# A GNN and mixture-of-experts network on one core: bias additions wait for the normalisation, and the start is put in another order

## The chip, the cores and the metric

The kernel runs on one NeuronCore of a Trainium2 chip, as one launch. The core has a matrix engine (PE in the profile), a vector engine (DVE), an activation engine (ACT), GpSimd (POOL) and a sync engine whose queue issues the transfers (SP). Each engine works through its own queue in order, and they wait for each other by semaphores. The metric is the device time of one execution in microseconds (us); less is better.

## The reference, cut to what matters

The input is x, 625 nodes of 256 values, and 20,000 edges (src, dst) sorted by dst. The network is two blocks, each with a graph part, a "mix" part and a mixture of experts. Only the first block's beginning is touched by the change:

```python
def _layernorm(x, axis=-1, eps=1e-05):
    m = jnp.mean(x, axis=axis, keepdims=True)
    v = jnp.var(x, axis=axis, keepdims=True)
    return (x - m) / jnp.sqrt(v + eps)

def gat_layer(x, src, dst, W, a_s, a_d, b):      # three of them, batchnorm and relu between
    h = x @ W
    e = jax.nn.leaky_relu((h @ a_s)[src] + (h @ a_d)[dst], 0.2)
    ...                                          # softmax over the edges of each dst, then a sum
    return out + b

def _forward(x, ...):                            # _L0_mix_ref, DEPTH = 4
    for i in range(DEPTH):
        h = _layernorm(x, ln1_g[i], ln1_b[i])
        x = x + _linear_attn(h, Wq[i], Wk[i], Wv[i], Wo[i], bo[i])
        h = _layernorm(x, ln2_g[i], ln2_b[i])
        x = x + (jax.nn.gelu(h @ W1[i] + b1[i], approximate=False) @ W2[i] + b2[i])
    return x

xn = _layernorm(x, axis=-1)
x = x + _L0_gnn_ref(xn, src, dst, ...) + _L0_mix_ref(xn[None], ...)[0]
x = x + _L0_ffn_ref(_layernorm(x, axis=-1)[None], ...)[0]
...
```

The mix part's first layer therefore normalises twice in a row: x to xn, and xn again (with gain and bias) for its attention.

## The kernel before

The 625 nodes are padded to 640, five tiles (NT) of 128 partitions by 256 columns (`x_res`, `x_mix`, `normed`). Everything is written by hand as one queue for each engine (`block.sync`, `gpsimd`, `scalar`, `vector`, `tensor`), and the order of the code is the order on the engine.

**A normalisation.** `normalise` (line 754) takes the statistics on DVE (lines 759 and 762), waits while POOL makes the reciprocal deviation `rstd` with an addition and a power (`norm`, lines 405 and 406), and then runs five `tensor_scalar` instructions on DVE (line 766), one for each tile. PE then turns the result (`turn_norm`, ten transposes, line 1258), after `keep_warm` has put some matmuls without use (line 1264) ahead of its wait. DVE and ACT each copy one half out of PSUM with gain and bias (`normT_half`, lines 777 and 524), and the projections begin (`product`, line 1252).

**Bias additions.** For each of the four layers POOL adds a bias row to `x_mix`, once ahead of the attention (line 451) and once ahead of the feed-forward part (line 458); the sum `x_bias` is read by DVE much later, in `residual` (line 933). In the last layer three more additions of the same size follow on POOL (lines 463 to 465). POOL's queue holds each addition directly behind the `norm` of the same normalisation, and no wait stands between the two but for `x_updated`, which has long come.

**The edges.** Five blocks of 128 dst nodes are counted with one-hot matrices (`count_block`: DVE line 833, ACT lines 549 and 558, PE line 1324). A column of the edge table holds 125 edges, four columns are a group, and each block runs over its own groups from a first to a last. These bounds are computed on the chip: DVE compares every edge with both bounds of each block (lines 786 and 787), PE adds over the partitions (line 1296), and `spans` makes the bounds on DVE (lines 795 to 814), after which DVE, ACT and PE load them into registers (lines 822, 544 and 1307).

**The start in order.** On DVE: the comparisons, x's statistics, the normalisation to `x_mix`, half a copy into `gat_in`, the second statistics and normalisation, half a copy into `normed_T`, `spans`, `count_block(0)`. On PE: the count of the blocks, 7 matmuls of `keep_warm`, x_mix turned, 12 of `keep_warm`, normed turned, the q projection, `count_block(0)`.

Of the kernel before, what the change touches and what calls it, by code (L numbers as in the profile page):

```python
# [21 lines left out]
P = 128  # L22
# [7 lines left out]
EP = 125  # L30
ET = EDGES // EP
# [52 lines left out]
def build(nc, t):  # L84
    ctx = ExitStack()
    with ctx:
# [23 lines left out]
        rstd = sb("rstd", [P, NT])  # L110

# [4 lines left out]
        span_g = sb("span_g", [1, 1, NT])  # L116
        marked = sb("marked", [1, NT * EGN])
        group_f = sb("group_f", [1, EGN])
        group_r = sb("group_r", [1, EGN])
# [84 lines left out]
        in_block = count_room[:, 0:NT * ET].rearrange("p (b t) -> p b t", b=NT)  # L204
# [59 lines left out]
        def expert_down(h, u):  # L264
# [11 lines left out]
                 "normT_dve normT_act in_block_ready block_counts span_ready hot_ready squared hot_act "  # L276
# [117 lines left out]
        def _(pool):  # L394
# [13 lines left out]
            def norm(n):  # L408
# [14 lines left out]
            pool.iota(group_f[0:1, :], pattern=[[1, EGN]], base=1, channel_multiplier=0, allow_small_or_imprecise_dtypes=True)  # L423
# [12 lines left out]
            pool.memset(zero_b[:], 0.0)  # L436
            link(pool.memset(v_tok[:, :, :, P:P + 1], 1.0))
# [3 lines left out]
                               fill=0.0, base=LAST - 1, pattern=[[0, KD]], channel_multiplier=-1).then_inc(S["consts_ready"], 1)  # L441
            norm(1)
            nth = 1
            for i in range(DEPTH):
                nth += 1
                norm(nth)
                if i == 0:
                    pool.wait_ge(S["rows_loaded"], 16)
                if i > 0:
                    pool.wait_ge(S["x_updated"], 2 * i)  # L450
                pool.tensor_tensor(x_bias[:], x_mix[:], row("bo", i)[:, None, :].broadcast_to([P, NT, D]),
# [5 lines left out]
                pool.wait_ge(S["x_updated"], 2 * i + 1)  # L457
                ins = pool.tensor_tensor(x_bias[:], x_mix[:], row("ff_b2", i)[:, None, :].broadcast_to([P, NT, D]), ALU.add)
# [51 lines left out]
        def _(act):  # L510
# [20 lines left out]
            act.wait_ge(S["consts_ready"], 1)  # L531
            act.wait_ge(S["cols_loaded"], 16)
            normT_half(1, gat_in[:, 1, :])
# [71 lines left out]
            for i in range(DEPTH):  # L605
# [3 lines left out]
                normT_half(nth, normed_T[:, 1, :], col("ln1_g", i, 1), col("ln1_b", i, 1))  # L609
# [134 lines left out]
        def _(dve):  # L744
# [37 lines left out]
            dve.wait_ge(S["edges_loaded"], 32)  # L782
            link(dve.tensor_copy(edge_f[:], edge_i[:]))
            dve.tensor_scalar(minus_dst, edge_f[:, 1, :], -1.0, None, ALU.mult)
            for b in range(NT):
                link(dve.tensor_scalar(in_block[:, b, :], edge_f[:, 1, :], float(P * b), None, ALU.is_ge))
                ins = dve.scalar_tensor_tensor(out=in_block[:, b, :], in0=edge_f[:, 1, :], scalar=float(P * (b + 1)),
                                               in1=in_block[:, b, :], op0=ALU.is_lt, op1=ALU.mult)
            link(ins)
            dve.sem_inc(S["in_block_ready"], 1)  # L790
            def spans():
                dve.wait_ge(S["block_counts"], 1)
                for h in range(2):
                    c = NT * ET // 2
                    ins = dve.tensor_reduce(present[0:1, h * c // EG:(h + 1) * c // EG],
                                            gps[0:1, 512 * h:512 * h + c].rearrange("p (g s) -> p g s", s=EG), AX.X, ALU.add)
# [42 lines left out]

            dve.wait_ge(S["x_loaded"], 16)  # L840
            link(normalise(x_res, x_mix))
            dve.sem_inc(S["norm_ready"], 1)
            normT_half(gat_in[:, 0, :])


# [886 lines left out]
```

## Time and profile before

| | |
|---|---|
| median of 3 runs | 984.26 us (983.62 to 984.9) |
| the profiled execution | 985.51 us, of which the span from first to last instruction is 983.8 us |
| PE busy | 792.5 us, 81% of the span |
| DVE busy | 506.2 us, 51% |
| ACT busy | 294.2 us, 30% |
| POOL busy | 131.0 us, 13% |
| chain that ended last | PE 56%, DVE 23%, issue 6%, POOL 5%, DMA 4%, ACT 3% |
| mean granted TensorE clock | 0.906 of full speed |

The shares are averages over some thirty stages with different limits. The chain of waits is followed back from the last instruction to what released it, and so says which engine ended last at each place; the listing in order of time says beside it what ran there and for how long an engine had been idle.

### The profile page before, as it was taken

To read this page: it belongs to the slowest core of one execution; us is meant where nothing else is said; L and a number is where in the kernel's file an instruction comes from. 1 tells how busy PE (TensorE), PEld (TensorE's weight loads), DVE (VectorE), ACT (ScalarE), POOL (GpSimd) and SP (SyncE) were. 2 spreads that over 40 slices of the span, in tenths; PEclk is the share of its full clock that TensorE was granted. 3 is DMA by queue.
4 is the path that set the end of the run, shared out by engine and by line. 5 is a ranking of instruction groups with operands and counts; after the bars stand their busy time and mean duration, and the time that the engine had idled before them with its cause. 6 is when DMAs were issued, how large, how long until landed. Compare 5 with 4: busy or idle time off the path is not lost.

```text
span 983.8 us, 13315 instructions
## 1 busy us (share of the span) xinstructions
PE 792.5 (81%) x4106; PEld 579.9 (59%) x4106; DVE 506.2 (51%) x1259; ACT 294.2 (30%) x593; POOL 131.0 (13%) x117
## 2 busy tenths in 40 slices
PE   4788778998999799958957999848799797479990
PEld 1343336786677658734746889727556353368880
DVE  5788785345445535561231222248838987323334
ACT  0456544513342333303011111101027681013220
POOL 4000001010101101040021000050004700320004
PEclk9998999999999999987957989969799899579995
DMA  9900001000300110030113534440002000177712
GB/s 345 330 1 0 0 1 43 1 1 0 129 1 1 59 71 0 1 129 0 55 64 118 192 130 155 171 139 1 0 1 87 1 1 0 38 242 261 240 40 80
DMA packets 31911, 76.87 MB, mean 78 GB/s; under 512 B 2931, under 2 KB 22262, under 8 KB 27894
## 3 DMA queue, kind: packets, MB, share of 16 engines
q1 hardware_dynamic: 29942, 70.99, 20.3%
q0 software_dynamic: 1920, 5.25, 1.7%
q8 instruction: 28, 0.46, 0.2%
q14 instruction: 21, 0.17, 0.1%
HBM read 61.17 MB, written 15.06 MB: 77 GB/s over the span
## 4 chain that ended last, share of the span: by engine, by line
PE 56%; DVE 23%; issue 6%; POOL 5%; DMA 4%; ACT 3%; DVEq 2%; ACTq 1%; SPq 0%; POOLq 0%
PE mps L1252 32%; PE gps L1547 8%; PE gps L1252 4%; DVE normed L766 4%; PE mps L1630 3%; PE gps L1324 2%; DVE arena L1124 2%; POOL expert_in L474 2%; DVE arena L881 2%; PE gps L1287 2%; DVE graph L833 1%; PE mps L1258 1%; DVE arena L885 1%; POOL rstd L406 1%; DMA graph<-expert_in 1%
## 5 line engine op out<-in xcount | busy, mean ns | idle before, releaser
L1252 PE MATMUL mps<-q_T,ff_w 128*128 128x128 f32 x800 | 102.2, 287 | 5.4 <-issue 3.7
L1252 PEld LDWEIGHTS mps<-q_T,ff_w 128*128 128x128 f32 x800 | 99.4, 202 | 11.8 <-issue 10.8
L1547 PE MATMUL gps<-ff_w,att_T 128*128 128x256 f32 x400 | 92.6, 380 | 0.0
L881 DVE TENSOR_TENSOR arena<-arena 128x640 f32<-128x640 f32 x55 | 52.3, 963 | 76.0 <-ACT arena L591 64.8
L1252 PE MATMUL mps<-normed_T,ff_w 128*128 128x512 f32 (+1 forms) x288 | 84.9, 451 | 5.1 <-DVE normed_T L777 3.1
L1252 PE MATMUL mps<-ff_w,arena 128*128 128x256 f32 x360 | 79.0, 380 | 4.3 <-ACT arena L529 4.3
L1547 PEld LDWEIGHTS gps<-ff_w,att_T 128*128 128x128 f32 x400 | 73.4, 191 | 8.6
L1324 PE MATMUL gps<-graph 125*128 125x512 bf16 x352 | 66.8, 323 | 14.0 <-DVE graph L833 8.6
L1252 PEld LDWEIGHTS mps<-ff_w,arena 128*128 128x128 f32 x360 | 68.0, 190 | 14.3 <-ACT arena L529 5.3
L1264 PE MATMUL mps<-zero_b 125*128 125x512 bf16 x139 | 39.8, 446 | 44.1 <-DMA expert_in<-normed,slot_i 24.9
L405 POOL TENSOR_SCALAR var_eps<-mv 128x5 f32<-128x5 f32 x15 | 3.9, 258 | 525.5 <-DVE mv L762 521.7
L682 ACT ACTIVATE att_T<-mps,moe_b 128x128 f32<-128x128 f32 x100 | 33.6, 365 | 126.5 <-PE mps L1252 126.4
L1252 PEld LDWEIGHTS mps<-normed_T,ff_w 128*128 128x128 f32 x288 | 46.0, 198 | 42.6 <-issue 37.5
L1088 DVE TENSOR_SCALAR att_T<-mps,moe_b 128x128 f32<-128x128 f32 x100 | 32.5, 349 | 68.5 <-PE mps L1252 68.5
L833 DVE TENSOR_SCALAR graph<-iota,edge_f 125x640 bf16<-125x640 f16 x176 | 60.1, 381 | 1.4 <-PE gps L1324 1.4
L1324 PEld LDWEIGHTS gps<-graph 125*128 125x128 bf16 x352 | 25.5, 103 | 55.0 <-DVE graph L833 47.6
L1264 PEld LDWEIGHTS mps<-zero_b 125*128 125x128 bf16 x139 | 14.8, 110 | 66.3 <-issue 38.7
L1630 PE MATMUL mps<-arena,gat_w 128*33 128x512 f32 (+1 forms) x160 | 48.7, 461 | 6.3 <-DVE arena L885 6.3
L1096 DVE COPY arena<-gps 128x256 f32 x36 | 15.3, 425 | 70.4 <-PE gps L1547 70.4
L766 DVE TENSOR_SCALAR normed<-x_mix,mv,rstd 128x256 f32<-128x256 f32 x40 | 41.9, 1109 | 13.1 <-POOL rstd L406 13.1
L1252 PE MATMUL mps<-mix_w,normed_T 128*128 128x256 f32 x200 | 44.6, 381 | 4.7 <-DVE normed_T L777 4.1
L885 DVE SCALAR_TENSOR_TENSOR arena<-arena,graph 128x640 f32<-128x640 f32 x55 | 46.6, 865 | 0.0
(297 smaller groups left out, 1222.4 us busy)
## 6 DMA issues: line engine op xcount, KB each, us to landing
ff_w<-in_moe_w SPq DMA_DIRECT2D x16, 1024.0 KB, 7.0
ff_w<-in_moe_w SPq DMA_DIRECT2D x32, 512.0 KB, 4.5
ff_w<-in_ff_w SPq DMA_DIRECT2D x8, 1024.0 KB, 11.1
expert_out<-arena SPq DMA_DIRECT2D x36, 128.0 KB, 1.7
mix_w<-in_mix_w SPq DMA_DIRECT2D x4, 1024.0 KB, 4.9
expert_in<-arena SPq DMA_DIRECT2D x1, 3456.0 KB, 21.7
expert_out<-arena SPq DMA_DIRECT2D x1, 3456.0 KB, 30.2
graph<-expert_in SPq DMA_DIRECT2D x1, 2432.0 KB, 10.4
```

Of the source, the lines that this page charges most:

```text
L474: pool.indirect_dma_start(xs, bass.IndirectOffsetOnAxis(ap=slot_i[:, s, i:i + 1], axis=0), normed[:, i, :], None).then_inc(S["scattered"], 16)
L682: ins = act.activation(hid_chunk[:, j, :], mps[:, 1024 * h + q * P:1024 * h + (q + 1) * P], ACT.Relu, bias=moe_b1[:, m, e * 4 * Q + j:e * ...
L766: ins = dve.tensor_scalar(dst[:, i, :], src[:, i, :], mv[:, i, 0:1], rstd[:, i:i + 1], ALU.subtract, ALU.mult)
L833: dve.tensor_scalar(hot_src[:, s, :], iota[0:EP, :], edge_f[:, 0, c], None, ALU.is_equal)\
L881: dve.tensor_tensor(p1[:, i, :], p1[:, i, :], p2(i), ALU.max).then_inc(S["prob2_taken"], 1)
L885: dve.scalar_tensor_tensor(out=p1[:, i, :], in0=p1[:, i, :], scalar=1.0, in1=count_src[:, i, :], op0=ALU.min, op1=ALU.mult).then_inc(S["pr ...
L1088: ins = dve.tensor_scalar(hid_chunk[:, j, :], mps[:, c:c + P], moe_b1[:, m, e * 4 * Q + j:e * 4 * Q + j + 1], 0.0, ALU.add, ALU.max)
L1252: ins = pe.matmul(out[:, c:c + w], lhsT, rhs[:, c:c + w], start=(n == 0), stop=(n == len(pairs) - 1))
L1264: pe.matmul(mps[:, 5 * 512:6 * 512], zero_b[:, 0:P], zero_b[:], start=True, stop=True)
L1324: ins = pe.matmul(gps[:, c:c + w], hot_dst[:, s, :], hot_src[:, s, c:c + w], start=False, stop=False, skip_group_check=True)
L1547: ins = pe.matmul(gps[:, 512:512 + D], hid_chunk[:, j, :], wd[:, j, :], start=(j == 0), stop=(j == J - 1))
L1630: ins = pe.matmul(mps[0:DH + 1, c:c + n], xh[:, s, h, :], head_prob[h % 2][:, s, c:c + n], start=(s == 0), stop=(s == NT - 1))
```

## The change

It has four parts.

- **POOL's bias additions** wait for `norm_ready` of their own normalisation, which DVE signals after its last `tensor_scalar`. The first of them also waits for `span_ready`.
- **Both first normalisations from one set of statistics.** The statistics of x are taken before the edges are looked at. POOL makes two scales from them, one for x to xn (`rstd`) and one for x normalised twice (`rstd_12`, the variance scaled by 1+eps and eps squared added). `normalise_first` makes `normed` and later `x_mix` directly from x. PE turns `normed` first and runs the q projection on it; x_mix is turned after that, its second half into `gps`. One normalisation's statistics and one `keep_warm(7)` go.
- **Edges.** One transfer of 128 partitions by 2 by 160, padded with -1, in place of two of 125 partitions. A column now holds 128 edges. Over the five blocks the counting runs over 8, 10, 9, 9 and 8 groups where it ran over 9, 9, 9, 9 and 8.
- **Span arithmetic.** Edges are compared with each block's lower bound alone (bf16, one instruction for each block), PE counts in bf16, and the bounds come from differences between neighbouring blocks in 7 small instructions behind the reductions where there were 11.

ACT gets an early `Square` of five columns, ahead of its first wait for PE.

```diff
-EP = 125
-ET = EDGES // EP
+EP = 128
+ET = 160
...
-            sp.dma_start(edge_i[:, 0, :], t["src"]).then_inc(S["edges_loaded"], 16)
-            sp.dma_start(edge_i[:, 1, :], t["dst"]).then_inc(S["edges_loaded"], 16)
+            sp.dma_start(edge_i[:], t["edges"]).then_inc(S["edges_loaded"], 16)
...
+            pool.wait_ge(S["var_ready"], 1)
+            link(pool.tensor_scalar(var_eps[:], mv[:, :, 1], 1.0 + EPS, EPS * EPS, ALU.mult, ALU.add))
+            pool.tensor_tensor(rstd_12[:], var_eps[:], minus_half[:, 0:NT], ALU.pow).then_inc(S["rstd_ready"], 1)
+            pool.wait_ge(S["rstd_ready"], 1)
             norm(1)
...
-                norm(nth)
                 if i == 0:
+                    pool.wait_ge(S["span_ready"], 1)
                     pool.wait_ge(S["rows_loaded"], 16)
+                else:
+                    norm(nth)
                 if i > 0:
                     pool.wait_ge(S["x_updated"], 2 * i)
+                pool.wait_ge(S["norm_ready"], nth)
                 pool.tensor_tensor(x_bias[:], x_mix[:], row("bo", i)[:, None, :].broadcast_to([P, NT, D]),
...
                 pool.wait_ge(S["x_updated"], 2 * i + 1)
+                pool.wait_ge(S["norm_ready"], nth)
                 ins = pool.tensor_tensor(x_bias[:], x_mix[:], row("ff_b2", i)[:, None, :].broadcast_to([P, NT, D]), ALU.add)
...
+            dve.wait_ge(S["x_loaded"], 16)
+            for i in range(NT):
+                ins = dve.bn_stats(stats[:, i, :], x_res[:, i, :])
+            link(ins)
+            for i in range(NT):
+                ins = dve.bn_aggr(mv[:, i, :], stats[:, i, :])
+            ins.then_inc(S["var_ready"], 2)
+
+            dve.wait_ge(S["edges_loaded"], 16)
             link(dve.tensor_copy(edge_f[:], edge_i[:]))
+            for b in range(NT):
+                dve.tensor_scalar(at_least[:, b, :], edge_f[:, 1, :], float(P * b), None, ALU.is_ge).then_inc(S["at_least_ready"], 1)
...
+            def normalise_first(dst, r, n):
+                norms[0] += 1
+                dve.wait_ge(S["rstd_ready"], n)
+                for i in range(NT):
+                    ins = dve.tensor_scalar(dst[:, i, :], x_res[:, i, :], mv[:, i, 0:1], r[:, i:i + 1], ALU.subtract, ALU.mult)
+                link(ins)
+                dve.sem_inc(S["norm_ready"], 1)
+
+            normalise_first(normed, rstd_12, 1)
+            dve.wait_ge(S["block_counts"], 1)
...
+            ins.then_inc(S["counts_taken"], 1)
+            dve.wait_ge(S["cols_loaded"], 16)
+            normT_half(normed_T[:, 0, :], col("ln1_g", 0, 0), col("ln1_b", 0, 0))
+            normalise_first(x_mix, rstd, 2)
...
+            link(dve.tensor_reduce(span_f[:], marked[:], AX.X, ALU.max))
...
+            dve.sem_inc(S["span_ready"], 1)
+            dve.wait_ge(S["normT_filled"], 3)
+            turns[0] += 1
+            dve.tensor_copy(gat_in[:, 0, :], bank(4)).then_inc(S["normT_dve"], 1)
...
-            turn_norm(x_mix, warm=7)
...
                 if i == 0:
+                    pe.wait_ge(S["norm_ready"], 2)
+                    turn(x_mix, 0, bank(4)).then_inc(S["normT_filled"], 1)
+                    turn(x_mix, 1, gps[:, 0:NP]).then_inc(S["normT_filled"], 1)
+                    turns[0] += 1
                     pe.wait_ge(S["span_ready"], 1)
+                    norm_turned()
                     count_block(0)
```

PE's queue at the start, before (a name on the left of the arrow is written, those on the right are read; the line is that of the helper):

```order
L1296 MATMUL gps<-graph,ones 1x400 x2
L1264 MATMUL mps<-zero_b 128x512 x7
L1258 MATMUL mps<-ident,x_mix 128x128 x10
L1264 MATMUL mps<-zero_b 128x512 x12
L1258 MATMUL mps<-ident,normed 128x128 x10
L1252 MATMUL mps<-mix_w,normed_T 128x256 x10
L1307 TENSOR_LOAD span_i
```

and after:

```order
L1317 MATMUL mps<-graph,ones_b 1x480
L1317 MATMUL mps<-graph,ones_b 1x320
L1286 MATMUL mps<-zero_b 128x512 x12
L1280 MATMUL mps<-ident,normed 128x128 x10
L1274 MATMUL mps<-mix_w,normed_T 128x256 x10
L1280 MATMUL mps<-ident,x_mix 128x128 x5
L1280 MATMUL gps<-ident,x_mix 128x128 x5
L1328 TENSOR_LOAD span_i
```

The turning of x_mix went from ahead of the q projection to behind it, the 7 matmuls went, and the 12 stand directly behind the counts.

DVE's queue at the start, after (before, it is as the kernel's section tells):

```order
L797 BN_STATS stats<-x_res 128x6 x4
L800 BN_AGGR mv<-stats 128x2 [waits s_dve_step]
L800 BN_AGGR mv<-stats 128x2 x4
L804 CAST edge_f<-edge_i 128x320 [waits s_edges_loaded]
L806 TENSOR_SCALAR graph<-edge_f 128x160 [waits s_dve_step]
L806 TENSOR_SCALAR graph<-edge_f 128x160 x4
L807 TENSOR_SCALAR graph<-edge_f 128x160
L814 TENSOR_SCALAR normed<-x_res,mv,rstd 128x256 [waits s_rstd_ready]
L814 TENSOR_SCALAR normed<-x_res,mv,rstd 128x256 x4
L822 TENSOR_REDUCE present<-mps 1x120 [waits s_dve_step,s_block_counts]
L822 TENSOR_REDUCE present<-mps 1x80
L790 TENSOR_SCALAR normed_T<-mps,cols 128x640 [waits s_normT_filled,s_cols_loaded]
```

The statistics moved ahead of the edges, and the edges' work lies between the statistics and the first use of POOL's scale.

POOL's queue at the last layer's second normalisation, before:

```order
L405 TENSOR_SCALAR var_eps<-mv 128x5 [waits s_var_ready]
L406 TENSOR_TENSOR rstd<-var_eps,minus_half 128x5 [waits s_pool_step]
L458 TENSOR_TENSOR x_bias<-x_mix,rows 128x1280 [waits s_x_updated]
L463 TENSOR_TENSOR x_res<-x_res,gat_out 128x1280 [waits s_agg_kept,s_pool_step]
L464 TENSOR_TENSOR x_res<-x_res,rows 128x1280 [waits s_pool_step]
L465 TENSOR_TENSOR x_bias<-x_bias,x_res 128x1280 [waits s_pool_step]
```

and after:

```order
L404 TENSOR_SCALAR var_eps<-mv 128x5 [waits s_var_ready]
L405 TENSOR_TENSOR rstd<-var_eps,minus_half 128x5 [waits s_pool_step]
L467 TENSOR_TENSOR x_bias<-x_mix,rows 128x1280 [waits s_norm_ready,s_x_updated]
L472 TENSOR_TENSOR x_res<-x_res,gat_out 128x1280 [waits s_agg_kept,s_pool_step]
L473 TENSOR_TENSOR x_res<-x_res,rows 128x1280 [waits s_pool_step]
L474 TENSOR_TENSOR x_bias<-x_bias,x_res 128x1280 [waits s_pool_step]
```

Nothing moved in the row of instructions; the addition, and the three linked behind it, now wait for `norm_ready`.

## Rows read from the trace of the kernel before

**Rows 1.** Chain of waits, first 60 us: start, length (us), engine, tile, line.
```profile
1.82 5.39 DMA edge_i<-in_dst
...
10.69 2.83 PE gps L1296 x4
...
32.11 1.19 DVEq L822
```

**Rows 2.** Instructions in time, start: start, length, engine, line, operation, [idle before <-releaser].
```profile
5.51 0.19 POOL L440 TENSOR_SCALAR_AFFINE_SELECT v_tok<-v_tok 128x2 f32<-128x2 f32 x1
...
10.71 1.73 DVE L759 BATCH_NORM_STATS2 stats<-x_res 128x6 f32<-128x256 f32 x5 [0.22 <-DVE graph L787]
...
14.59 1.70 DVE L766 TENSOR_SCALAR x_mix<-x_res,mv,rstd 128x256 f32<-128x256 f32 x5 [1.66 <-POOL rstd L406]
...
20.07 2.29 PE L1264 MATMUL mps<-zero_b 125*128 125x512 bf16 x5 [2.25 <-ACT gat_in L522]
...
21.74 2.77 PE L1264 MATMUL mps<-zero_b 125*128 125x512 bf16 x8
21.84 2.88 POOL L451 TENSOR_TENSOR x_bias<-x_mix,rows 128x1280 f32<-128x1280 f32 x1
21.91 4.26 DVE L766 TENSOR_SCALAR normed<-x_mix,mv,rstd 128x256 f32<-128x256 f32 x5 [1.65 <-POOL rstd L406]
...
26.28 1.31 PE L1258 MATMUL mps<-ident,normed 128*128 128x128 f32 x10 [1.78 <-DVEq L941]
...
28.61 4.55 PE L1252 MATMUL mps<-mix_w,normed_T 128*128 128x256 f32 x20 [1.02 <-DVE normed_T L777]
...
34.94 0.44 PE L1312 MATMUL gps<-zero_b 125*128 125x512 bf16 x2 [1.77 <-issue]
...
35.95 5.82 PE L1324 MATMUL gps<-graph 125*128 125x512 bf16 x26 [0.57 <-DVE graph L833]
```

**Rows 3.** Transfers: tile, queue, count, size, us from issue to landing.
```profile
x_res<-in_x SPq DMA_DIRECT2D x1, 640.0 KB, 4.5
```

**Rows 4.** Instructions in time, layer 0's second normalisation and first up-projection.
```profile
155.62 1.46 PE L1264 MATMUL mps<-zero_b 125*128 125x512 bf16 x6
...
157.55 1.31 PE L1258 MATMUL mps<-ident,normed 128*128 128x128 f32 x10 [0.47 <-DVEq L989]
...
162.32 0.79 ACT L529 ACTIVATE arena<-mps,cols 128x640 f32<-128x640 f32 x1 [1.24 <-PE mps L1252]
```

**Rows 5.** The transposes of layer 2's second normalisation.
```profile
347.58 1.31 PE L1258 MATMUL mps<-ident,normed 128*128 128x128 f32 x10 [0.80 <-DVEq L989]
```

**Rows 6.** DVE after layer 1's first normalisation.
```profile
214.39 0.94 DVE L777 TENSOR_SCALAR normed_T<-mps,cols 128x640 f32<-128x640 f32 x1 [4.03 <-PE mps L1258]
```

**Rows 7.** Instructions in time, last layer's second normalisation and what follows.
```profile
429.44 4.48 PE L1264 MATMUL mps<-zero_b 125*128 125x512 bf16 x20
...
433.27 11.98 DVE L766 TENSOR_SCALAR normed<-x_mix,mv,rstd 128x256 f32<-128x256 f32 x5 [1.64 <-POOL rstd L406]
...
441.90 2.88 POOL L465 TENSOR_TENSOR x_bias<-x_bias,x_res 128x1280 f32<-128x1280 f32 x1
445.36 2.40 PE L1258 MATMUL mps<-ident,normed 128*128 128x128 f32 x10 [11.44 <-DVEq L989]
...
453.42 0.79 ACT L529 ACTIVATE arena<-mps,cols 128x640 f32<-128x640 f32 x1 [3.44 <-PE mps L1252]
...
476.86 0.69 DVE L933 TENSOR_TENSOR x_res<-mps,x_bias 128x512 f32<-128x512 f32 x1 [29.18 <-PE mps L1252]
```

**Rows 8.** Busy time by stretch: us, PE, PEld, DVE, ACT, POOL, PEclk, DMA, GB/s.
```profile
436.00:438.00 2.00, 0.00 (x0) 0.00 (x0) 2.00 (x2) 0.00 (x0) 1.92 (x2) 0.63 1.02 426
```

**Rows 9.** POOL and DVE in the second block's graph part, in time.
```profile
753.34 17.39 POOL L499 TENSOR_TENSOR normed<-normed,rows 128x1280 f32<-128x1280 f32 x1 [1.82 <-DVE normed L766]
...
767.87 0.33 DVE L1202 COPY mix_w<-mps 128x165 f32<-128x165 f32 x1
```

**Rows 10.** POOL's power in the last normalisation of the kernel, in time.
```profile
976.63 1.28 POOL L406 TENSOR_TENSOR rstd<-var_eps,minus_half 128x5 f32<-128x5 f32 x1
```

More of the change, by code:

```diff
@@ L531, in _ @@
             act.wait_ge(S["consts_ready"], 1)
+            act.activation(pair[:, :, 0], ones[:, 0:NT], ACT.Square)
             act.wait_ge(S["cols_loaded"], 16)
-            normT_half(1, gat_in[:, 1, :])
+            normT_half(1, normed_T[:, 1, :], col("ln1_g", 0, 1), col("ln1_b", 0, 1))
+            act.wait_ge(S["normT_filled"], 4)
+            act.activation(gat_in[:, 1, :], gps[:, 0:NP], ACT.Copy).then_inc(S["normT_act"], 1)
             turn_no = act.alloc_register("act_hot_turn")
@@ new lines, in _ @@
+            link(dve.tensor_tensor(ge[:, 0:NT - 1, :], ge[:, 0:NT - 1, :], ge[:, 1:NT, :], ALU.subtract))
+            for u in range(2):
+                ins = dve.scalar_tensor_tensor(out=marked[:, u], in0=ge, scalar=0.0, in1=group_f[:, u, None, :].broadcast_to([1, NT, EGN]),
+                                               op0=ALU.is_gt, op1=ALU.mult)
+            link(ins)
+            link(dve.tensor_reduce(span_f[:], marked[:], AX.X, ALU.max))
+            link(dve.tensor_scalar(span_f[:, 0, :], span_f[:, 0, :], 1.0, -1.0, ALU.max, ALU.mult))
@@ L939, in _ @@
             for i in range(DEPTH):
-                link(normalise(x_mix, normed, stats_taken=i > 0))
-                dve.sem_inc(S["norm_ready"], 1)
-                normT_half(normed_T[:, 0, :], col("ln1_g", i, 0), col("ln1_b", i, 0))
                 if i == 0:
-                    spans()
                     count_block(0)
                 else:
+                    link(normalise(x_mix, normed, stats_taken=True))
+                    dve.sem_inc(S["norm_ready"], 1)
+                    normT_half(normed_T[:, 0, :], col("ln1_g", i, 0), col("ln1_b", i, 0))
                     gat_normalise(i - 1)
@@ L1291, in _ @@
             pe.wait_ge(S["consts_ready"], 1)
-            pe.wait_ge(S["in_block_ready"], 1)
-            blocks = in_block.rearrange("p b t -> p (b t)")
-            for h in range(2):
-                c = NT * ET // 2
-                ins = pe.matmul(gps[0:1, 512 * h:512 * h + c], ones[0:EP, 0:1], blocks[:, h * c:(h + 1) * c], start=True, stop=True)
+            pe.wait_ge(S["at_least_ready"], NT)
+            blocks = at_least.rearrange("p b t -> p (b t)")
+            for h, b0, b1 in ((0, 0, 3), (1, 3, NT)):
+                ins = pe.matmul(mps[0:1, 512 * h:512 * h + (b1 - b0) * ET], ones_b[:], blocks[:, b0 * ET:b1 * ET], start=True, stop=True)
             ins.then_inc(S["block_counts"], 1)
@@ L1681, in column @@
         return v.reshape(-1, P).T
-    arrays = {"x": np.concatenate([a["x"], np.zeros((NP - N, D), np.float32)]), "src": a["src"].reshape(ET, EP).T, "dst": a["dst"].reshape(ET, EP).T}
+    edges = np.full((2, ET * EP), -1, np.int32)
+    edges[0, 0:EDGES], edges[1, 0:EDGES] = a["src"], a["dst"]
+    arrays = {"x": np.concatenate([a["x"], np.zeros((NP - N, D), np.float32)]), "edges": edges.reshape(2, ET, EP).transpose(2, 0, 1)}
     cols = np.zeros((P, NCOL), np.float32)
```

61 lines of the change are left out of this document (21 added, 40 removed).

## The prediction, made before the changed kernel ran

> **What bounds the kernel now.** I read the chain of waits first, then the instructions in order of time at the places where DVE's line 766 or the start stands in it. Three things are to be seen.
>
> First, the start is one chain through DVE and PE. The edges land at 7.21 us, the block counts run from 10.69, the registers are loaded from 32.11 [rows 1], and the first matmul of the counting itself comes at 35.95 [rows 2]. Nothing after it can come sooner.
>
> Second, line 766 has two speeds. Without POOL beside it, five instructions take 1.70 us; where POOL's bias addition began 0.07 us earlier, the same five take 4.26 [rows 2], which is the addition's 2.88 and then four at 1.70 / 5 = 0.34. All eight normalisations of the four layers show this. In seven of them one addition of 2.88 us costs 2.56 us; in the last layer's second, four additions follow each other and the five take 11.98 us [rows 7], one slipping in at each seam.
>
> Third, what this costs depends on PE. Behind layer 0's second normalisation PE has filled the time until 157.08 with its six warming matmuls and then waited only 0.47 us [rows 4]; layer 1 shows the same 0.47, layer 2 0.80 [rows 5]. Ahead of the attention of layers 1 to 3, DVE waits 4.03 us for the transposes after it has finished [rows 6], since PE still sums the graph part. In the last layer PE waits 11.44 us [rows 7].
>
> **The bias additions.** Where the DVE instructions are no longer held, the five take 1.70 us.
> - Attention of layers 1 to 3: DVE is ready 2.56 us earlier and waits 2.56 us longer: nothing. The addition itself moves 1.8 us later and ends before DVE's next instruction.
> - Feed-forward of layers 0 to 2: PE's warming matmuls become the later ones, and the transposes start behind them: 0.47 + 0.47 + 0.80 = 1.7 us out of 3 x 2.56. The bounds are 0 (PE finds another reason to wait) and 1.7. The moved addition runs for about 2.9 us from 155.0 and so ends as DVE's copy out of PSUM begins, no row puts anything else on DVE there.
> - Feed-forward of layer 3: the five end at 433.27 + 1.70 = 434.97; PE's 20 warming matmuls end at 433.92, so the transposes start at 435.1 and not 445.36: 10.3 us. There is a second part. The granted clock fell while PE waited (0.63 of full speed over 436 to 438 [rows 8], so it went from 2.4 to 1.2 GHz there), the ten transposes took 2.40 us against 1.31 in layer 0, and from their start to the first gelu it took 453.42 - 445.36 = 8.06 us against 162.32 - 157.55 = 4.77 [rows 4, 7]. With a gap of 1.2 us in place of 11.44 I take the clock to stay at 2.4 GHz: 3.3 us more, 13.6 in all. The bounds are 8.3 (DVE's one copy waits up to 2 us for a seam of POOL, below, and the clock falls all the same) and 13.6.
>
> What is queued behind the new wait: on POOL the three other additions of layer 3. They end at about 435.1 + 11.7 = 446.8, and their only reader is DVE's line 933, which waits for the down-projection until 476.86 now [rows 7] and about 463 then. Sixteen us of cover; in the other layers it is longer than 30.
>
> **The copy beside POOL.** In layer 3 POOL's additions now run while DVE copies `normed_T` out of PSUM with gain and bias. The nearest row is a copy out of PSUM in the second block: POOL's line 499, a 2.88 us kind of addition, lasted 17.39 us there and ended at 770.73, so it worked from 767.85, and DVE's copy at 767.87 ran beside it in 0.33 us and was not held until 770.73 [rows 9]. So I cost the copy beside POOL at nothing; the far bound is one seam, 2 us, as each instruction of line 766 got one. The Trainium skill (SBUF — State Buffer, Who interferes with whom) puts it as a lock: one shared port pair, held for the whole instruction by whoever came first, and not used by a DVE instruction with at most one SBUF input outside its two-port modes. By that rule the copy costs nothing too, and both rows agree.
>
> **The start.** I rebuild it from the same kinds of rows.
> - x lands at 0.81 + 4.5 = 5.3 us [rows 3], POOL's constants are done at 5.70 [rows 2] and get two small operations more: DVE begins at 5.9. From the start of the statistics to the first use of POOL's scale it is 14.59 - 10.71 = 3.88 us: the normalisation to `normed` runs from 9.8 to 11.5.
> - Between lies the edges' work: 12 DVE instructions took 10.69 - 7.21 = 3.48 us [rows 1]. Six of them stand before the counts now: 1.74, from 8.15 to 9.9. One transfer in place of two lands no later than now.
> - The counts took 2.83 us [rows 1]. 800 columns of bf16 at 2.29 / 5 = 0.46 us for 512 [rows 2] make 0.7: until 10.6.
> - Then PE runs the 12 warming matmuls ahead of its wait. The same 12 took from 20.07 to 24.51 so far (the one at 21.74 stands in both rows), 4.4 us, and would take 5.5 if all went at 0.46 [rows 2]. I take 4.9, between the two: the transposes of `normed` start at 15.5 (15.0 to 16.1). DVE is ready since 11.5, so **PE's warming is the bound here, not the normalisation**, and 4.0 us of what was freed on DVE goes into it.
> - From transposes to q projection it is 28.61 - 26.28 = 2.33, and the projection takes 4.55 [rows 2]: until 22.4. DVE meanwhile copies, makes `x_mix` and then the spans. From the transposes to the register loads it is 32.11 - 26.28 = 5.83 now, copy and longer spans included [rows 1, 2]; with 1.70 for `x_mix` that is 15.5 + 7.5 = 23.0 at the latest, before the counting needs them.
> - Turning x_mix and copying it out of PSUM: at most the same 2.33: 24.7. The registers' loads began at 32.11 and PE's next matmul came at 34.94, 2.83 us [rows 1, 2]: 27.5. Two matmuls with zeros, 0.44: the counting begins at 28.0 in place of 35.95. That is **8.0 us**, 7.2 to 9.0 by the bounds of the warming, by half a microsecond less for the edges' work, and by whether the counting waits 0.57 us for DVE as it does now.
> - The first bias addition runs at about 21 to 25, under the projection and the register loads. The counting has as many groups as before (44), one fewer in block 0 and one more in block 1: nothing. ACT's early `Square` brings its table load ahead of the time it is needed; it cost nothing on the path, since now DVE and POOL end later there.
>
> **The sum.** 8.0 + 1.7 + 13.6 = 23.3 us. The profiled execution took 985.51, 1.25 above the median of the three runs; against it that is 962.2, against the median 961.0. I give the latter.
>
> **Rivals.**
> 1. DVE's copy in layer 3 is held after all, up to the first seam (2.0 us), and the clock falls in that gap as it does now (3.3): 963 to 966. For: it reads two columns of scalars from SBUF, which the copy at 767.87 does not. Against: [rows 9].
> 2. POOL's own small operations hold DVE at the start. Two powers now run while DVE casts and compares edges, where so far DVE was idle. No row has these two side by side; the nearest is the kernel's end, where a power took 1.28 us with DVE at work on other instructions [rows 10]. If the comparisons wait for one power or for both, PE's counts and warming come 1.3 to 2.6 us later: 962.3 to 963.6. The Trainium skill's rule on the port pair (SBUF — State Buffer, Who interferes with whom) speaks for this case: a cast and a comparison from SBUF to SBUF may take two ports, and whoever comes second is held. By that rule, with the comparisons second, the sum would be about 22.
> 3. The change doesn't do what it says in layer 3: DVE is held by something other than the additions, or these catch it just the same. Then 13.6 us are not gained: 974.6. Against: the five took 1.70 wherever POOL was idle.
> 4. Slower than before. The one mechanism I can price is TensorE's clock in layer 3's feed-forward. From the transposes to DVE's first residual it is 476.86 - 445.36 = 31.5 us [rows 7], 28.2 without the 3.3 of the slow beginning; all of it at 1.2 GHz would add 28.2 to 961.0, so 989. It decides once 23.3 of those 28.2 are lost, over four fifths of the stretch. For: the clock does fall there now, during the wait [rows 8]. Against: that wait of 11.44 us goes, and behind the short wait of layer 0 the first gelu comes after 4.77 us [rows 4], which is the quick rate.
>
> **How the numbers follow.** Forecast 0.70, rival 1 0.10, rival 2 0.12, rival 3 0.05, rival 4 0.03 (of it 0.02 slower, 0.01 within 0.2%, about what a measurement of this kernel can tell from no change). So faster by over 0.2%: 0.97, within: 0.01, slower: 0.02. The range: by the bounds of the terms the gain lies between 7.2 + 0 + 8.3 = 15.5 and 9.0 + 1.7 + 13.6 = 24.3; stretches at 1.2 GHz during the counting may fall otherwise by 2 us or so. I take gains of 16.8 to 26.8: 957.5 to 967.5. It leaves out rivals 3 and 4 and a tail.
>
> **What would show it.** Line 766's successor takes 1.7 us in all eight places; the ten transposes of layer 3 start about 1.3 us after the warming matmuls and take 1.3; the gaps of 0.47 and 0.80 are gone; the counting's first matmul stands near 28 us, with PE's 12 warming matmuls directly ahead of the transposes of `normed`. It would be wrong if additions still overlap the five, if the first counting matmul stands after 30 us, or if the granted clock is at half in layer 3's up-projection.

## The result and the profile after

| | median, us | runs | profiled execution | its span |
|---|---|---|---|---|
| before | 984.58 | 983.62 to 984.92 (4) | 985.51 | 983.8 |
| after | 963.34 | 961.59 to 963.65 (4) | 963.10 | 961.4 |

*Before* and *after* name the two kernels from here on. The ratio is 0.9775 (95% interval 0.9760 to 0.9791). The gain is 21.2 us between the medians and 22.4 between the profiled executions; the forecast was 23.3 and 961.0.

The chain of waits of the kernel after, at the start (start, us, what) answers to [rows 1]:

```profile
5.88 1.75 DVE stats L797 x5
...
8.34 0.89 DVE graph L806 x5
...
9.36 0.82 PE mps L1317 x2
10.19 4.03 PE mps L1286 x12
14.21 0.56 PE mps L1280 x5
...
16.39 4.56 PE mps L1274 x20
...
22.79 2.93 issue
25.72 0.44 PE gps L1333 x2
```

The chain goes as forecast: statistics, comparisons, counts (line 1317), the 12 warming matmuls (1286), the transposes of `normed` (1280), the q projection (1274). Then the three engines that count load their registers.

The instructions in order of time of the same kernel: the start, answering to [rows 2], then layer 0's second normalisation [rows 4] and the last layer's [rows 7].

```profile
8.34 0.88 DVE L806 TENSOR_SCALAR graph<-edge_f 128x160 bf16<-128x160 f32 x5
8.47 1.19 POOL L445 TENSOR_TENSOR rstd<-var_eps,minus_half 128x5 f32<-128x5 f32 x1
...
9.70 1.71 DVE L814 TENSOR_SCALAR normed<-x_res,mv,rstd 128x256 f32<-128x256 f32 x5 [0.33 <-POOL rstd L445]
...
19.45 0.14 DVE L838 SCALAR_TENSOR_TENSOR span_i<-span_f 1x5 int32<-1x5 f32 x1
19.73 2.90 POOL L459 TENSOR_TENSOR x_bias<-x_mix,rows 128x1280 f32<-128x1280 f32 x1 [8.25 <-DVEq L840]
...
21.53 0.82 DVE L843 COPY gat_in<-mps 128x640 f32<-128x640 f32 x1 [1.93 <-PE mps L1280]
...
26.00 1.23 PE L1345 MATMUL gps<-graph 128*128 128x512 bf16 x5
...
145.27 1.70 DVE L779 TENSOR_SCALAR normed<-x_mix,mv,rstd 128x256 f32<-128x256 f32 x5 [1.64 <-POOL rstd L405]
147.18 2.90 POOL L467 TENSOR_TENSOR x_bias<-x_mix,rows 128x1280 f32<-128x1280 f32 x1 [1.94 <-DVEq L1011]
147.72 1.46 PE L1286 MATMUL mps<-zero_b 128*128 128x512 bf16 x6
149.02 1.25 PE L1280 MATMUL mps<-ident,normed 128*128 128x128 f32 x10
...
422.94 1.71 DVE L779 TENSOR_SCALAR normed<-x_mix,mv,rstd 128x256 f32<-128x256 f32 x5 [1.64 <-POOL rstd L405]
424.75 1.31 PE L1280 MATMUL mps<-ident,normed 128*128 128x128 f32 x10 [1.17 <-DVEq L1011]
424.84 2.90 POOL L467 TENSOR_TENSOR x_bias<-x_mix,rows 128x1280 f32<-128x1280 f32 x1 [1.94 <-DVEq L1011]
425.56 0.94 DVE L790 TENSOR_SCALAR normed_T<-mps,cols 128x640 f32<-128x640 f32 x1 [0.92 <-PE mps L1280]
...
429.52 0.79 ACT L538 ACTIVATE arena<-mps,cols 128x640 f32<-128x640 f32 x1 [1.24 <-PE mps L1274]
```

- The counting begins at 26.00 in place of 35.95, so 9.95 us were gained by then.
- The five normalising instructions take 1.70 us wherever the addition follows them; in the last layer 1.71 in place of 11.98, and from transposes to the first gelu 4.77 in place of 8.06.
- The copy at 425.56 lies inside POOL's addition and takes 0.94, as without it.

To see where the time went, I cut every trace at POOL's `var_eps<-mv`, which stands in each normalisation. **Counting** goes from the first counting matmul to layer 0's second normalisation (with the mean granted clock), **layers** from there to layer 3's second, **last** from there to the normalisation ahead of the first mixture of experts, **M1** to that ahead of the second mixture, **M2** to the kernel's last. All 12 experiments stand here at once:

| kernel | first count | counting (clock) | layers | last | M1 | M2 |
|---|---|---|---|---|---|---|
| before | 35.95 | 115.67 (0.93) | 280.10 | 57.21 | 341.26 | 145.83 |
| e3 last wait only | 36.27 | 116.69 (0.96) | 280.09 | 43.48 | 336.71 | 145.59 |
| e4 before, long warming | 36.02 | 115.56 (0.96) | 280.10 | 53.81 | 338.75 | 145.90 |
| e1 all waits, old start | 33.97 | 117.17 (0.93) | 277.70 | 43.49 | 338.85 | 145.27 |
| e2 new start, one wait | 27.35 | 115.17 (0.95) | 279.74 | 57.73 | 338.92 | 149.39 |
| after | 26.00 | 117.72 (0.91) | 277.67 | 43.48 | 341.15 | 147.07 |
| e9 after, again | 25.93 | 116.90 (0.93) | 277.67 | 43.48 | 338.78 | 147.29 |
| e5 short warming, start | 24.02 | 118.60 (0.92) | 277.69 | 43.49 | 338.74 | 149.79 |
| e6 no warming, layers | 26.52 | 114.56 (0.96) | 273.81 | 43.49 | 341.58 | 150.10 |
| e8 both | 25.11 | 119.25 (0.90) | 273.78 | 45.17 | 337.59 | 147.32 |
| e12 both, tiles moved | 26.75 | 118.59 (0.92) | 273.78 | 45.18 | 337.63 | 146.82 |
| e7 no early Square | 27.39 | 112.56 (0.97) | 277.69 | 43.49 | 341.22 | 147.66 |
| e10 the same, again | 30.55 | 116.09 (0.93) | 277.70 | 43.49 | 340.63 | 147.22 |
| e11 longer spans | 27.43 | 115.27 (0.93) | 277.67 | 43.49 | 341.36 | 146.97 |

Before minus after: 9.95 - 2.05 + 2.43 + 13.73 + 0.11 - 1.24, and 0.5 lost behind the last cut, make the 22.4. The columns "layers" and "last" repeat to a few hundredths; the others scatter by microseconds where the code is the same.

### The profile page after: what moved, and what is told of

Read it like the earlier page. It is cut to its first block, busy times and chain, and to the rows that moved or that the text cites. A ratio compares the mean times of both kernels' runs of the same rounds, so it can differ in the third digit from the quotient of the medians.

```text
span 961.4 us, 13290 instructions
## 1 busy us (share of the span) xinstructions
PE 784.2 (82%) x4097; PEld 578.9 (60%) x4097; DVE 473.4 (49%) x1240; ACT 293.4 (31%) x594; POOL 131.6 (14%) x119
## 4 chain that ended last, share of the span: by engine, by line
PE 61%; DVE 19%; issue 6%; POOL 5%; DMA 4%; ACT 3%; DVEq 1%; ACTq 1%; SPq 0%; POOLq 0%
PE mps L1274 33%; PE gps L1574 8%; PE gps L1274 6%; PE mps L1657 3%; PE gps L1345 2%; PE gps L1309 2%; DVE arena L1146 2%; POOL expert_in L483 2%; DVE arena L904 2%; PE mps L1286 2%; DVE graph L861 1%; DVE arena L908 1%; DMA graph<-expert_in 1%; PE mps L1280 1%; DVE normed L779 1%
## 5 line engine op out<-in xcount | busy, mean ns | idle before, releaser
L1274 PE MATMUL mps<-normed_T,ff_w 128*128 128x512 f32 (+1 forms) x288 | 82.5, 442 | 5.1 <-DVE normed_T L790 4.1
L1345 PE MATMUL gps<-graph 128*128 128x512 bf16 x352 | 66.4, 322 | 13.6 <-DVE graph L861 9.1
L1286 PE MATMUL mps<-zero_b 128*128 128x512 bf16 x132 | 36.0, 431 | 41.9 <-DMA expert_in<-normed,slot_i 24.9
L861 DVE TENSOR_SCALAR graph<-iota,edge_f 128x640 bf16<-128x640 f16 x176 | 60.2, 381 | 1.6 <-PE gps L1345 1.6
L1345 PEld LDWEIGHTS gps<-graph 128*128 128x128 bf16 x352 | 25.3, 103 | 54.5 <-DVE graph L861 46.0
L1286 PEld LDWEIGHTS mps<-zero_b 128*128 128x128 bf16 x132 | 13.7, 107 | 61.5 <-issue 33.6
L1274 PEld LDWEIGHTS mps<-mix_w,normed_T 128*128 128x128 f32 x200 | 37.6, 190 | 10.7 <-DVE normed_T L790 5.0
```

Source lines behind the costliest of these rows:

```text
L861: dve.tensor_scalar(hot_src[:, s, :], iota[0:EP, :], edge_f[:, 0, c], None, ALU.is_equal)\
L1274: ins = pe.matmul(out[:, c:c + w], lhsT, rhs[:, c:c + w], start=(n == 0), stop=(n == len(pairs) - 1))
L1286: pe.matmul(mps[:, 5 * 512:6 * 512], zero_b[:, 0:P], zero_b[:], start=True, stop=True)
L1345: ins = pe.matmul(gps[:, c:c + w], hot_dst[:, s, :], hot_src[:, s, c:c + w], start=False, stop=False, skip_group_check=True)
```

## The experiments

**e1, e2, e3, e4: the parts.** e1 is before with the two waits of the change alone; e2 is after with them only at the first addition; e3 is before with the wait in one place; e4 is before with more warming.

```
e1, both additions:   + pool.wait_ge(S["norm_ready"], nth)
e2, first addition:   + if i == 0:  pool.wait_ge(S["norm_ready"], nth)     second: - pool.wait_ge(...)
e3, second addition:  + if i == DEPTH - 1:  pool.wait_ge(S["norm_ready"], nth)
e4:  - turn_norm(normed, warm=6 if i < GAT else 20)
     + turn_norm(normed, warm=6 if i < GAT else 72)
```

> The kernel before with one edit: every bias addition waits for norm_ready of its own normalisation; the start keeps its old order. Theory (POOL's addition holds DVE's five tensor_scalar, and the moved addition holds nothing): about 13.7 us at the last layer, 2.1 at the feed-forward normalisations of layers 0 to 2, nothing at the attention of layers 1 to 3, and 1.7 at the very first, where the 12 warming matmuls end at 24.5 and become the bound: 967.1 us. Rival (what was gained came from the new start, whatever POOL does): 980 us or more.

> The changed kernel without the waits for norm_ready on POOL, but for the first addition: only the new start is left. Theory (the parts add up): 963.3 + 13.7 + 2.1 = 979.1 us, line 779's five instructions take 4.27 us again in the six normalisations of layers 0 to 2 that follow and 12 us in the last, and the first counting matmul stays at 26 us. Rival (the waits and the start overlap in what they save): under 975.

> The kernel before with the wait for norm_ready at one place alone, the last layer's second bias addition, ahead of the four additions in a row. Theory (nearly all that the waits bring is brought there): 984.6 - 13.7 = 970.9 us, with the ten transposes starting 10.3 us earlier and the first gelu 13.6 us earlier. Rival (the gain is spread evenly over the eight normalisations, 2.5 us each): 982 us.

> The kernel before with 72 warming matmuls in place of 20 ahead of the last layer's second normalisation, so that PE works until about 444.8 us and the transposes start at 445.4 as before. DVE is held as before. Theory (of the 13.6 us, 3.3 are TensorE's clock, which falls while PE waits): transposes in 1.3 us, first gelu 4.8 us behind their start, 981.3 us. Rival (the slow beginning of the feed-forward has another cause, such as weights still on their way or ACT's table load): 984.6 us.

Beside a before of 984.76 us they measured:
- e1 967.47, ratio 0.9830 (0.9815 to 0.9844)
- e2 977.13, ratio 0.9931 (0.9911 to 0.9950)
- e3 969.56, ratio 0.9855 (0.9838 to 0.9873)
- e4 980.61, ratio 0.9962 (0.9949 to 0.9975)

e1, e3 and e4 come within 1.4 us of their theories; e2 lies between, 2.0 below its theory and 2.1 above the rival's bound. Its start is not the reason: it gained 8.6 us (counting from 27.35), less than that of after. In the stretches with the waits e2 loses what the theory says, 2.07 in "layers" and 14.25 in "last"; counting and M1, which scatter, were 2.6 and 2.2 shorter than in after, and M2 2.3 longer. The gains of e1 (17.3) and e2 (7.6) sum to more than the 21.2 of the whole change, in part because the wait at the first addition is in both; in e1 the counting begins 1.98 us earlier than in before.

The one wait of e3 shortens "last" by 57.21 - 43.48 = 13.73 us. In e2, where the waits are missing, the slow speed is back, and so is PE's small wait in layer 0 [rows 4]:

```profile
144.00 2.88 POOL L467 TENSOR_TENSOR x_bias<-x_mix,rows 128x1280 f32<-128x1280 f32 x1
144.07 4.26 DVE L779 TENSOR_SCALAR normed<-x_mix,mv,rstd 128x256 f32<-128x256 f32 x5 [1.64 <-POOL rstd L405]
...
148.44 1.31 PE L1280 MATMUL mps<-ident,normed 128*128 128x128 f32 x10 [0.46 <-DVEq L1011]
```

e4 separates the two parts of the 13.7. DVE is held as before, but PE keeps working until the transposes. The instructions in order of time, last layer:

```profile
429.39 15.71 PE L1264 MATMUL mps<-zero_b 125*128 125x512 bf16 x72
...
433.23 12.03 DVE L766 TENSOR_SCALAR normed<-x_mix,mv,rstd 128x256 f32<-128x256 f32 x5 [1.64 <-POOL rstd L406]
...
445.37 1.31 PE L1258 MATMUL mps<-ident,normed 128*128 128x128 f32 x10 [0.27 <-DVEq L989]
...
450.13 0.80 ACT L529 ACTIVATE arena<-mps,cols 128x640 f32<-128x640 f32 x1 [1.24 <-PE mps L1252]
```

The transposes begin where they did and take 1.31 in place of 2.40, the first gelu comes at 450.13 in place of 453.42, and "last" is 3.40 us shorter. So 3.4 of the 13.7 is the clock that fell during the wait [rows 8], and 10.3 the hold itself.

**e5, e6, e8: PE's warming as the new bound.**

```
e5:  - turn_norm(normed, warm=12 if i == 0 else 0)      + turn_norm(normed, warm=4 if i == 0 else 0)
e6:  - turn_norm(normed, warm=6 if i < GAT else 20)     + turn_norm(normed, warm=0 if i < GAT else 20)
e8:  both
```

> The changed kernel with 4 warming matmuls in place of 12 ahead of the first normalisation's transposes. Theory: at the start PE's warming is the bound, as the forecast said. In the changed kernel it runs from 10.12 to 14.22 and `normed` is ready at 11.4. Four matmuls at the 0.46 us of a cold clock end at 12.0, so the transposes start at 12.0 to 12.3 in place of 14.05, the first counting matmul comes near 24.0 in place of 26.0, and the time falls by 1.8 to 2.0 us, from 963.3 to 961.4. Rival: the eight matmuls taken away are paid back by the clock. The ten transposes then take 2.4 us in place of 1.25 and the q projection is up to twice its 4.56 for part of its length, so that the first counting matmul comes at 26.0 or later and the time is 963 to 966.

> The changed kernel without the six warming matmuls ahead of the second normalisation of layers 0 to 2. Theory: since the bias addition no longer holds DVE, `normed` is ready before PE's warming ends (layer 0: at 146.97, against the warming's 147.72 and 1.46), and the warming alone holds the transposes, which then begin 1.3 us earlier in each of the three layers: 3.9 us, so 959.4. Rival: the clock falls without them, as in the last layer of the kernel before, and what is gained ahead of the transposes is lost in them and in the up-projection; the first gelu comes no earlier and the time is 963 to 970.

> The changed kernel with both cuts of the warming: 4 in place of 12 ahead of the first normalisation, none ahead of the second of layers 0 to 2. Theory: both are bounds of their own and add, 1.9 + 3.9 = 5.8 us, so 957.5. Rival: the clock gives back at one of the two places, and the time is that of the better single cut, 959 to 961.5; or at both, and it is 963 or more.

Beside a before of 984.18 us they measured:
- e5 963.66, ratio 0.9792 (0.9770 to 0.9814)
- e6 960.19, ratio 0.9765 (0.9739 to 0.9791)
- e8 957.13, ratio 0.9724 (0.9705 to 0.9744)

For e5 the trace shows the theory's start: transposes at 11.79 in place of 14.05 and the counting 1.98 us earlier. The instructions of PE in order of time:

```profile
10.11 1.89 PE L1286 MATMUL mps<-zero_b 128*128 128x512 bf16 x4
11.79 1.55 PE L1280 MATMUL mps<-ident,normed 128*128 128x128 f32 x10
...
24.02 0.74 PE L1345 MATMUL gps<-graph 128*128 128x512 bf16 x2
```

Its median, though, is the rival's, and not for the rival's reason: the transposes took 1.55 against 1.25 and the projection an unchanged 4.56, but counting was 0.9 longer than in after and M2 2.7, both in the scattering columns. A gain of 2 us at the start isn't resolved by five runs here. e6's median is 3.2 us below after's, and "layers" is exactly 277.67 - 273.81 = 3.86 us shorter, the theory's 3.9. In layer 0 its transposes follow PE's previous work (143.87 and 1.38) directly, and the first gelu keeps the quick rate:

```profile
142.63 1.71 DVE L779 TENSOR_SCALAR normed<-x_mix,mv,rstd 128x256 f32<-128x256 f32 x5 [1.64 <-POOL rstd L405]
143.87 1.38 PE L1309 MATMUL gps<-ident,score 128*128 128x128 f32 x10 [0.54 <-ACT score L586]
...
145.08 1.26 PE L1280 MATMUL mps<-ident,normed 128*128 128x128 f32 x10
...
149.80 0.80 ACT L538 ACTIVATE arena<-mps,cols 128x640 f32<-128x640 f32 x1 [1.23 <-PE mps L1274]
```

e8 is the fastest kernel of the study, 6.2 us below after by the medians and near the theory's 957.5, but not by the theory's sum: "layers" gave its 3.9, the start 0.9 in place of 1.9 (its transposes took 2.34 us), and "last" took 1.69 back; M1, which scatters, made up for it. Busy time by stretch (us, PE, PEld, DVE, ACT, POOL, PEclk, DMA, GB/s) at the start of its last up-projection:

```profile
422.00:424.00 2.00, 0.98 (x9) 0.77 (x8) 0.94 (x1) 1.12 (x2) 2.00 (x1) 0.95 1.00 422
424.00:426.00 2.00, 2.00 (x3) 0.97 (x4) 0.00 (x0) 1.05 (x1) 1.92 (x2) 0.50 0.58 238
426.00:428.00 2.00, 2.00 (x7) 1.00 (x7) 0.00 (x0) 0.04 (x1) 1.92 (x2) 0.70 0.00 0
428.00:430.00 2.00, 2.00 (x9) 1.10 (x8) 0.00 (x0) 0.75 (x1) 2.00 (x1) 1.00 0.00 0
```

The clock went to 1.2 GHz for about 3 us behind the short waits of 1.17 and 1.02 us that PE has there in after too, where it stayed at 2.4. That is rival 4's mechanism, at 1.7 us and not 28. It came in e8 and e12, which have both cuts, and not in e5, e6 or after; why is open.

**e7, e10: the early Square.** Both are after without it; e10 is e7 once more, for its trace.

```
- act.activation(pair[:, :, 0], ones[:, 0:NT], ACT.Square)
```

> The changed kernel without ACT's early Square. The forecast costed the Square at nothing on the path, since in the kernel before DVE and POOL ended later there. Theory: in the changed kernel ACT's first instruction with a table is the copy of half of `normed_T` at 15.41, directly behind PE's transposes, and the q projection waits for both halves; a table load of 1.28 us would fall there, DVE's half being done at 15.82 and ACT's at 16.29, so the projection starts some 1.2 us later and the time is 964.5. Rival: the table load goes ahead of ACT's wait by itself, and the time stays at 963.3.

> The kernel without the early Square once more, for its trace alone. Its counting stretch took 112.6 us at a clock of 0.97, 5.2 less than that of the changed kernel, though it began 1.2 later. Theory (chance from execution to execution): it comes back to anything from 113 to 119 us. Rival (the later start sets the clock of the counting): 112.6 again to within 0.5, and what the early Square gains at the start is lost behind it.

e7 measured 961.33, ratio 0.9775 (0.9755 to 0.9795); e10 965.70 in its single run, beside a before of 983.31. ACT's and PE's instructions in e7 show the load where the theory put it, behind the transposes, PE waiting 2.39 us in place of 1.09:

```profile
15.30 1.28 ACT L533 ACT_TABLE_LOAD   x1 [15.30 <-PE mps L1279]
...
16.60 0.89 ACT L533 ACTIVATE normed_T<-mps,cols 128x640 f32<-128x640 f32 x1
...
17.58 4.55 PE L1273 MATMUL mps<-mix_w,normed_T 128*128 128x256 f32 x20 [2.39 <-issue]
```

So the Square is worth about 1.3 us at the start. The time doesn't show it: counting was 5.2 us shorter than in after, with PE at a higher clock. Busy time by stretch, counting, after and then e7:

```profile
26.00:143.72 117.72, 95.47 (x487) 47.04 (x486) 97.17 (x323) 63.26 (x186) 0.00 (x0) 0.91 0.19 65
```

```profile
27.39:139.95 112.56, 87.92 (x475) 42.60 (x486) 96.64 (x322) 63.15 (x186) 0.00 (x0) 0.97 0.19 64
```

e10 has 116.09 at 0.93, so the short counting of e7 was chance and not an effect of the later start. With the code of e7 its own start came out 3.2 us longer (first count 30.55 against 27.39): the twelve warming matmuls took 5.1 us up to the transposes in place of 3.8, and the projection, behind the same wait of 2.39, took 6.14 in place of 4.55, with a granted clock of 0.50 over 20 to 22 us:

```profile
18.91 6.14 PE L1273 MATMUL mps<-mix_w,normed_T 128*128 128x256 f32 x20 [2.39 <-issue]
```

Whether the longer wait for the table brought that slow projection is open; in e7 the same wait did not.

**e9: the changed kernel once more.**

> The changed kernel once more, for its trace alone. In the traces so far the stretch from the first counting matmul to layer 0's second normalisation takes between 112.6 and 119.3 us in kernels with the same code there (117.7 at a mean granted clock of 0.91 in the changed kernel), and the stretch from the first mixture of experts' normalisation to the kernel's last one between 482.3 and 491.7. Theory: the clock that is granted in these two differs from execution to execution, so this one gives other lengths, by a microsecond or more in at least one of the two, while the stretches between give 277.7 and 43.5 to within 0.1. Rival: the code ahead sets the clock, and all four lengths return to within 0.3 us.

960.07 us in one run, 3.0 below the profiled execution of the same kernel. Counting was 0.82 shorter, M1 2.37 shorter, "layers" and "last" the same to 0.01: the theory. M2 came back to 0.2.

**e11: longer span arithmetic.**

```
+ for _ in range(4):
+     link(dve.tensor_scalar(marked[:], marked[:], 1.0, None, ALU.mult))
```

> The changed kernel with four more linked instructions on the 400 elements of `marked` within the span arithmetic, some 0.35 to 0.5 us each, 1.4 to 2.0 in all. Theory, the forecast's: the spans lie beside the q projection, which is the later one (it ends at 20.95, the spans are done at 19.6, and DVE then waits 1.93 us for the transposes of x_mix); so the first bias addition moves from 19.73 by the added time, and the first counting matmul stays at 26.0 to within 0.5. Rival: the register loads of PE, DVE and ACT follow the spans and not the projection, and the counting begins later by the whole 1.4 to 2.0.

962.21 us, one run. DVE in order of time:

```profile
19.71 1.53 DVE L836 TENSOR_SCALAR marked<-marked 1x400 f32<-1x400 f32 x4
...
22.65 0.82 DVE L845 COPY gat_in<-mps 128x640 f32<-128x640 f32 x1 [0.36 <-PE mps L1282]
```

The projection began 1.12 us later than in after, by a slower warming, so I count from the copy at line 843 (845 here) to the first counting matmul: 26.00 - 21.53 = 4.47 in after, 27.43 - 22.65 = 4.78 here. The added 1.53 went into DVE's wait, 0.36 in place of 1.93, but for 0.3. So up to 1.5 us more of span arithmetic would be nearly hidden in this kernel; the old arithmetic itself was not run in the new start.

**e12: where the tiles lie.**

```
+ spare = sb("spare", [P, 48])
```

> The kernel with both cuts of the warming, and an unused tile of 192 bytes a partition declared behind `ones_b`. What it is about: from the normalisation ahead of the second mixture of experts to the kernel's last one, the four traces of kernels with the old start took 145.3 to 145.9 us, the nine with the new start 147.0 to 150.1, with the same code there; the third group of ACT's copies of `graph` waits for a DMA that lands 0.7 to 1.7 us later. The change declares other small tiles, so `graph`, `arena`, `ff_w1` and everything behind lie 832 bytes a partition further on, an odd multiple of 64; with the spare tile it is 1024. Theory: where the tiles lie sets how fast these DMAs land; with 1024 the stretch goes back to 145.3 to 145.9 and ACT's third group to 46.7 to 46.9 us after the stretch's start, and the time is 1.5 to 3.5 us below that of the kernel without the spare tile, 953.6 to 955.6. Rival: it is not the place (the padded edges, or the time at which the weights are asked for); the stretch stays at 147 or more, ACT's third group at 47.4 or later, and the time at 957.1.

957.58 us, ratio 0.9735 (0.9712 to 0.9758) beside a before of 984.80: the same as e8. M2 was 146.82 and ACT's third group came 47.2 us after its start, both between the bounds of theory and rival; the time is the rival's.

Its start is e8's, and the transposes took 2.34 us again, but the projection took 6.25 in place of 4.55 and the counting began at 26.75, later than in after. That is the mechanism of e5's rival. In the three traces with the short warming the start thus gained 1.98 (e5) and 0.89 (e8) and lost 0.75 (e12), so that cut's worth isn't shown.

What lengthens M2 in all ten traces with the new start is seen but not explained. It begins at a transfer of the tokens to the experts that lands later; ACT's instructions of before, then after, 46.8 and 47.6 us into M2:

```profile
877.02 0.42 ACT L661 ACTIVATE q_T<-graph 128x256 f32 x1 [3.83 <-DMA graph<-expert_in]
```

```profile
853.59 0.42 ACT L674 ACTIVATE q_T<-graph 128x256 f32 x1 [4.50 <-DMA graph<-expert_in]
```

The chain of waits has two slower transfers, this one and that of the last expert's result; before, then after:

```profile
865.80 10.36 DMA graph<-expert_in
...
957.90 1.70 DMA expert_out<-arena
```

```profile
841.62 11.09 DMA graph<-expert_in
...
934.30 2.48 DMA expert_out<-arena
```

In the four traces with the old start the first took 10.20 to 10.46 us and the second 1.70 to 1.71; in the ten with the new one it is 10.54 to 12.06 and 2.28 to 2.86. e12 has 10.54 and 2.63. The first is the lowest of the ten, and one trace can't tell that from scatter.

## Why the prediction came out as it did, step by step

- **The start, forecast 8.0: mis-sized, 9.95 measured**, outside the 7.2 to 9.0 given; 8.6 to 10.0 in the four traces with that start (first count 25.93 to 27.35: e9, after, e6, e2). The order was right, and the warming holds the transposes (e5). Three terms were too long: the counts ended at 10.1 and not 10.6; the warming took 3.9 up to the transposes and not 4.9; turning and copying x_mix took 1.83 and not 2.33. The warming's length differs between executions of the same twelve matmuls: 3.8 us up to the transposes in e7 and e9, 5.0 to 5.1 in e2, e10 and e11. So the forecast's 4.9 lies within what was seen, and that part of the 9.95 is the chance of one execution. From transposes to projection (2.34) and the projection (4.56) were as read from [rows 2].
- **"It cost nothing on the path", of the early Square: wrong.** In before the load itself was hidden, since other engines ended later. In after ACT's copy is on the path, and without the Square the load would be too, 1.3 us (e7). The gain was in the forecast only because the 2.33 from transposes to projection came from rows without a load.
- **The feed-forward of layers 0 to 2, forecast 1.7: mis-sized, 2.4 measured**, and all of it comes with the waits: e1, with the old start, takes 2.40 off "layers" (0.69, 0.69 and 1.02 in these three layers), after 2.43. PE's waits of 0.47, 0.47 and 0.80 are gone as forecast, and each layer gained about 0.2 more. In layer 0 the transposes begin 0.16 before the modelled end of the warming and take 1.25 in place of 1.31, which the sum of starts and lengths left out. The 0.80 of layer 2 is not a longer hold. It is the 0.47 of the other layers and a pause of DVE between the first of its five statistics (340.79, 0.18 us) and the other four, in before:

```profile
341.19 0.38 DVE L762 BATCH_NORM_AGGREGATE mv<-stats 128x2 f32<-128x6 f32 x4 [0.21 <-issue]
```

  All four traces with the old start have this pause and none of the ten with the new one; in e2, with the hold and without the pause, PE waits 0.46 there. So in after 0.34 of the 2.43 shows ahead of the cut, in layer 2's attention. Why the pause goes with the old start is open. The attention of layers 1 and 3 gave nothing, as forecast.
- **The last layer, forecast 13.6: 13.7**, as 10.3 and 3.4, each shown by itself (e3, e4).
- **"The counting: nothing": borne out, within the scatter.** The profiled execution gave 2.05 back there, but counting takes 115.97 us on average in the three traces with the code of before up to that cut (before, e3, e4) and 116.09 in the four with that of after (after, e9, e2, e6). Over all traces it runs from 112.6 to 119.3, with the granted clock. At the cut behind it the three stand at 151.6 to 153.0 and the four at 141.1 to 143.7, on average 9.5 us apart: the start's gain is kept.
- **What the forecast left out: the rest of the kernel.** It held everything behind the last layer to be unchanged. M2 took 145.3 to 145.9 us in the four traces with the old start and 146.8 to 150.1 in the ten with the new one, so at least 0.9 us is given back. In the profiled pair the forecast's terms came to 26.1 (9.95 + 2.43 + 13.73); losses of 2.05, 1.24 and 0.5 behind them, and 0.11 gained in M1, left 22.4, and between the medians it is 21.2. That this is within 2.1 of the forecast's 23.3 is in part luck: terms sized 2.8 too small in sum met losses that weren't forecast. The range of gains, 16.8 to 26.8, also begins above the 15.5 that the forecast's own bounds give; the result lies in both.
- **Rival 1** (the copy held at a seam) fell: 0.94 beside POOL in the last layer. **Rival 2** fell as well: the power at 8.47 took 1.19 us and the five comparisons beside it 0.88, and the counts followed at 9.36. The Trainium skill (SBUF — State Buffer, Who interferes with whom) has a one-source DVE instruction held by POOL only in a two-port mode; by that rule the comparisons weren't in one, and the trace agrees so far that they weren't held. **Rival 3** fell with e3. **Rival 4** did not occur in after.

## What to carry to other kernels

When a hold on one engine goes, look for what was put there to fill the wait: here the warming matmuls came to hold the transposes in four places. Cutting those of layers 0 to 2 gave 3.9 us in their own stretch in all three traces, of which the last layer took 1.7 back in two; the cut at the start gained in two traces and lost in one. Price an instruction that runs beside others in the kernel before by its place on the path of the kernel after. Where some stretches repeat to hundredths and others scatter by microseconds, judge an edit in its own stretch first and by the total only with many runs.

## What the runs showed of the hardware

- An addition on POOL begun 0.07 us ahead made DVE's five 128x256 instructions take 4.26 us in place of 1.70 (e2 against after). The comparisons from SBUF (0.88 us beside a power) and the copy out of PSUM (0.94 beside an addition) were not held.
- Executions of one program differ by microseconds, and in the same places: the start by 3.2 us between e7 and e10, the counting by 3.5 (granted clock 0.97 and 0.93), M1 by 2.4 between the two executions of the changed kernel, while "layers" and "last" repeat to 0.03.
- The waits of 1.17 and 1.02 us ahead of the last layer's up-projection left the clock at 2.4 GHz in most kernels with the waits for `norm_ready` ("last" 43.48 or 43.49) and sent it to 1.2 for about 3 us in two (45.17 and 45.18).
